# Turning the next tile's rows in the middle of a product, and an earlier routing of the first half

### What is the reference?

```python
def _moe_linear(x, router_w, expert_w):      # E = 8 experts, K = 2
    logits = x @ router_w.T
    vals, idx = jax.lax.top_k(logits, K)
    probs = jax.nn.softmax(vals, axis=-1)
    combine = jnp.einsum('tk,tke->te', probs, jax.nn.one_hot(idx, n_exp))
    for e in range(n_exp):
        out = out + combine[:, e:e + 1] * (x @ expert_w[e].T)

xt = layernorm(x + attention(layernorm(x)))  # 4096 x 256
g = _moe_linear(xt, router_gate, w_gate)     # 4096 x 1024
u = _moe_linear(xt, router_up, w_up)         # 4096 x 1024
inter = jax.nn.silu(g) * u
d = _moe_linear(inter, router_down, w_down)  # 4096 x 256
```

### What does the change do?

In every tile but the first, and but three of the down stage, `turn(g + 1)` moves from ahead of `product(g)` to between its halves, ahead of `turn_inner` where both stand there. The second eight early gate gathers come at every second tile instead of every third. Two gathers at the start of the down stage move ahead of the wait for the last stored products. In the last attention tiles VectorE makes the expert and token places and the first one-hots earlier, and TensorE adds the last batches of the table ahead of the last quarter of the projection.

```diff
 EARLY_H = {51 + 3 * n: n for n in range(HELD_H)}
-EARLY_H.update({116 + 3 * n: HELD_H + n for n in range(HELD_H)})
+EARLY_H.update({116 + 2 * n: HELD_H + n for n in range(HELD_H)})
...
             for s in range(2, AHEAD_DOWN):
                 gather_rows(DOWN.base + s)
+            for s in range(AHEAD_DOWN, AHEAD_DOWN + 2):
+                gather_rows(DOWN.base + s)
             products_stored(DOWN.base - 1)
             gather_products(HT)
-            gather_rows(DOWN.base + AHEAD_DOWN)
             gather_first(HT + 1, 1)
...
-                if s + AHEAD_DOWN < NT:
+                if s > 1 and s + AHEAD_DOWN < NT:
                     gather_rows(DOWN.base + s + AHEAD_DOWN)
...
-            def project(m, amid=None):
+            def project(m, behind={}):
                 pe.wait_ge(gated_ready.sem, gated_ready.after(m * KH + KH - 1))
-                for h in range(2):
-                    pe.wait_ge(proj_used.sem, proj_used.room(m * 2 + h))
-                    for s in (2 * h, 2 * h + 1):
-                        for c in range(KH):
...
-                    ins.then_inc(proj_mm.sem, 1)
-                    if h == 0 and amid is not None:
-                        amid()
+                for s in range(SUB):
+                    h = s // 2
+                    if s % 2 == 0:
+                        pe.wait_ge(proj_used.sem, proj_used.room(m * 2 + h))
+                    for c in range(KH):
...
+                    if s % 2 == 1:
+                        ins.then_inc(proj_mm.sem, 1)
+                    if s in behind:
+                        behind[s]()
...
-            project(M - 1, first_batches)
-            for b in range(2, BATCHES):
-                add_to_table(GATE_A, b, 3, 0)
+            def last_batches():
+                for b in range(2, BATCHES):
+                    add_to_table(GATE_A, b, 3, 0)
+
+            project(M - 1, {1: first_batches, 2: last_batches})
...
-            def beside(g, at, inner_at, first):
+            def beside(g, at, inner_at, first, turns):
+
+                def between():
+                    if turns:
+                        turn(g + 1)
+                    if at in inner_at:
+                        turn_inner(inner_at[at], first)
+
+                product(g, between)
                 if at in inner_at:
-                    product(g, lambda: turn_inner(inner_at[at], first))
                     inner_logits(inner_at[at], first)
-                else:
-                    product(g)
...
-                turn(g + 1)
-                beside(g, g, INNER_A, 1)
+                beside(g, g, INNER_A, 1, True)
...
-                if s + 1 < NT and s + 1 != SURE:
-                    turn(g + 1)
+                turns = s + 1 < NT and s + 1 != SURE
...
                 if s in (21, 22):
+                    turn(g + 1)
                     product(g, lambda: add_to_table(DOWN_B, 2 * (s - 21), 7, 0))
                 else:
-                    beside(g, s, INNER_DOWN, 5)
+                    beside(g, s, INNER_DOWN, 5, turns)
...
             take_ranks(GATE_A, 7, 0)
+            places_of_experts(GATE_A)
             projected_half(M - 2, xn_s[0], 0, xb_ready, xb_ready.after(M - 2))
-            places_of_experts(GATE_A)
+            places_of_tokens(GATE_A)
             projected_half(M - 2, xn_s[0], 1)
-            mixed_out(M - 1, 1, M // 2 - 1, {0: lambda: places_of_tokens(GATE_A)})
-            one_hots(GATE_A, 0)
+            mixed_out(M - 1, 1, M // 2 - 1, {0: lambda: one_hots(GATE_A, 0)})
             one_hots(GATE_A, 1)
```

More of the change, by code:

```diff
@@ L1219, in mix @@
                     ins.then_inc(mix_mm.sem, 1)
-            def project(m, amid=None):
+            def project(m, behind={}):
                 pe.wait_ge(gated_ready.sem, gated_ready.after(m * KH + KH - 1))
-                for h in range(2):
-                    pe.wait_ge(proj_used.sem, proj_used.room(m * 2 + h))
-                    for s in (2 * h, 2 * h + 1):
-                        for c in range(KH):
-                            ins = pe.matmul(bank[4 + h][:, (s % 2) * D:(s % 2 + 1) * D],
-                                            gated[c][:, s * P:(s + 1) * P], wo_sb[:, c, :], start=(c == 0),
-                                            stop=(c == KH - 1))
-                    ins.then_inc(proj_mm.sem, 1)
-                    if h == 0 and amid is not None:
-                        amid()
+                for s in range(SUB):
[3 more added lines that the diff above has]
+                    for c in range(KH):
+                        ins = pe.matmul(bank[4 + h][:, (s % 2) * D:(s % 2 + 1) * D],
+                                        gated[c][:, s * P:(s + 1) * P], wo_sb[:, c, :], start=(c == 0),
+                                        stop=(c == KH - 1))
+                    if s % 2 == 1:
+                        ins.then_inc(proj_mm.sem, 1)
+                    if s in behind:
+                        behind[s]()
             def turn_x2(m, *at):
```

### What did one profiled run look like?

How to read it: one execution, slowest core, us unless ns; L and a number is a source line. 1 busy time by engine, 2 the same in 40 slices (tenths; PEclk the granted TensorE clock), 3 DMA queues, 4 the chain that set the end, 5 groups by cost and what they waited for, 6 DMA issues and landing times.

```text
span 1306.0 us, 18704 instructions
## 1 busy us (share of the span) xinstructions
PE 1242.0 (95%) x5412; PEld 808.9 (62%) x5412; DVE 600.5 (46%) x1574; ACT 461.0 (35%) x818; POOL 450.4 (34%) x451
## 2 busy tenths in 40 slices
PE   5999999997999999999999999999789999999993
PEld 2545547886554444444455555544689988888882
DVE  6745333567555663223145445572356672113323
ACT  2434441330422222434244445543345632223322
POOL 3000021111322133433443444442577626444430
PEclk9999999999999999999999999999899999999997
DMA  7222264450876659796699999996899956576645
GB/s 228 97 97 96 102 269 165 158 225 19 303 277 228 250 198 312 268 367 244 246 411 403 419 405 402 358 350 253 333 387 383 356 214 202 156 276 181 178 134 209
DMA packets 96307, 331.67 MB, mean 254 GB/s; under 512 B 14144, under 2 KB 27328, under 8 KB 86368
## 3 DMA queue, kind: packets, MB, share of 16 engines
q0 software_dynamic: 38880, 132.28, 28.9%
q1 hardware_dynamic: 26368, 101.41, 21.0%
q10 hardware_dynamic: 30976, 96.90, 18.6%
HBM read 200.65 MB, written 129.89 MB: 253 GB/s over the span
## 4 chain that ended last, share of the span: by engine, by line
PE 87%; DMA 6%; DVE 3%; issue 2%; POOL 1%; ACT 1%; ACTq 0%; POOLq 0%; DVEq 0%; SPq 0%
PE bank L1339 51%; PE bank L1313 7%; PE bank L1155 4%; PE bank L1161 4%; PE bank L1227 4%; DMA sorted<-arena 4%; PE bank L1357 3%; PE bank L1216 2%; PE bank L1213 2%; PE bank L1183 2%; PE bank L1350 2%; PE bank L1149 1%; PE bank L1136 1%; PE bank L1244 1%; DMA arena<-sorted,pos_up 1%
## 5 line engine op out<-in xcount | busy, mean ns | idle before, releaser
L1339 PE MATMUL bank<-arena 128*128 x2272 | 778.0, 488 | 4.1 <-issue 2.5
L1339 PEld LDWEIGHTS bank<-arena 128*128 128x128 f32 x2272 | 414.4, 191 | 228.8 <-issue 203.5
L1883 DVE COPY arena<-bank 128x512 f32<-128x512 f32 x142 | 98.1, 691 | 278.5 <-PE bank L1339 186.3
L746 POOL DMA_INDIRECT arena<-x_d,ids x142 | 139.5, 982 | 231.9 <-PE bank L1313 136.4
L1017 ACT ACTIVATE arena<-bank 128x512 f32<-128x512 f32 x142 | 84.7, 597 | 322.8 <-PE bank L1339 246.7
L1313 PEld LDWEIGHTS bank<-ident,arena 128*128 128x128 f32 x852 | 104.9, 145 | 63.8 <-issue 56.6
L1313 PE MATMUL bank<-ident,arena 128*128 128x128 f32 x852 | 130.3, 276 | 7.4 <-DMA arena<-x_d,ids 5.3
L996 ACT ACTIVATE arena<-bank 128x256 f32<-128x256 f32 (+1 forms) x213 | 96.5, 453 | 103.7 <-PE bank L1313 102.3
L1964 DVE COPY arena<-bank 128x512 f32<-128x512 f32 x65 | 44.9, 691 | 146.3 <-PE bank L1313 145.5
L805 POOL DMA_INDIRECT y_d<-arena,slots x71 | 72.2, 1016 | 114.7 <-ACT arena L1011 108.0
L740 POOL DMA_INDIRECT arena<-inter_d,ids x71 | 72.1, 1016 | 57.9 <-DMA sorted<-arena 20.8
(11 more groups left out here) (239 smaller groups left out, 1218.7 us busy)
## 6 DMA issues: line engine op xcount, KB each, us to landing
sorted<-arena ACTq DMA_DIRECT2D x142, 512.0 KB, 6.1
arena<-in_w_gate SPq DMA_DIRECT2D x16, 1024.0 KB
arena<-in_w_up SPq DMA_DIRECT2D x16, 1024.0 KB
inter_d<-arena ACTq DMA_DIRECT2D x32, 512.0 KB, 7.9
gate_d<-arena SPq DMA_DIRECT2D x8, 1024.0 KB, 3.9
v_d<-arena SPq DMA_DIRECT2D x8, 1024.0 KB, 3.9
arena<-gate_d SPq DMA_DIRECT2D x8, 1024.0 KB, 4.8
arena<-v_d SPq DMA_DIRECT2D x8, 1024.0 KB, 6.8
```

Of the source, the lines that this page charges most:

```text
L746: pool.indirect_dma_start(rows_in[b], None, x2_d[0:known, :], indexed(ids[r][:, s:s + 1]))\
L1339: ins = pe.matmul(bank[4 + 2 * (g % 2) + h][:, 0:w], rows_t[g % 2][:, k * P:(k + 1) * P], w_sb_all[:, ds(slab * SLAB + (k * width + h * w) ...
L1883: dve.tensor_copy(y_s[g % Y_SLOTS][:, 512:1024], bank[5 + 2 * (g % 2)][:, :])\
```

### What were the times without the change?

| | before |
|---|---|
| median of three runs | 1312.69 us (1311.1 to 1313.22) |
| the profiled execution's own time | 1307.76 us |
| span of its profile | 1306.0 us |
| TensorE busy | 1242.0 us (95%) |
| VectorE, ScalarE, GpSimd busy | 600.5, 461.0, 450.4 us |
| mean granted TensorE clock | 0.986 |
| chain that ended last: TensorE, DMA, VectorE | 87%, 6%, 3% |

### Did it help?

Slower: a run takes 1.8% more time than it did.

The changed kernel takes 1336.43 us (median of 4 runs, 1334.71 to 1337.24) against 1312.2 us: 24.2 us more, a ratio of 1.0184 with a 95% interval from 1.0167 to 1.02.

A forecast was written before the change was run, and what follows sets the result against it. The prediction took TensorE, busy 95% of the span, to set the time from about 330 us on. It summed 1312.7 + 21 - 5.5 to about 1328 us and predicted 1327 us, range 1315 to 1333 us.

The forecast's parts named there:

- the main cause: Gate and up stages, first 16 token tiles: ScalarE's scaling starts at about 2.5 us instead of 0.5 us, delaying TensorE's inner-tile turn.
- the side: Whole kernel: predicted slower with chance 0.84, against faster 0.11 and within 0.2% 0.05.
- TensorE has almost no idle time that the middle turn could remove: From about 330 us on: TensorE is 95% busy, so turning rows inside a product removes no TensorE work.
- Its size, 2.0 and 0.7 us a tile, 21 us in all: Inner tiles of the first half: about 2.0 us added on eight odd tiles, 0.7 us on eight even, about 21 us.
- The denser early gathers: Second eight early gate gathers, at every second tile instead of every third: the prediction gave them no term or size.
- The earlier routing, a gain of 2.5 us: First half's routing done earlier: about 2.5 us gained from the 4.8 us wait for the first gathered rows.
- The reordered gathers of the down stage, a gain of 3 us: Start of the down stage: perhaps 3 us gained from its waits (4.0 us for the logits' copy) and the border.
- The strongest way to the other side, a chain that is absorbed: ScalarE no longer collides with product copies, absorbing the chain's later start; only gains remain, about 1307 us; faster 0.11.
- the forecast gain of 5.5 us: Gains subtracted in the forecast's sum: about 2.5 us from earlier routing and perhaps 3 us from the down stage's reordered gathers.

### Why the prediction had the main cause and the side right and the size wrong

The forecast was 1327 us, 1315 to 1333 us, slower; measured were 1336.43 us, 24.2 us more than before. Two things made the loss: at the 16 inner tiles of the first half TensorE waited for a result whose making now starts later (15.5 us when this alone was done to the kernel before), and at the last of these tiles its gathers stood in GpSimd's queue behind an early gather that waited (9.0 us, given back when only the order was changed). Point by point:

- **TensorE has almost no idle time that the middle turn could remove.** Right by the times. Turning the rows in the middle of the product throughout, and changing nothing else, took 1328.27 us, and doing it only on the 16 tiles ahead of an inner tile of the first half 1327.96 us: on the other tiles it moves nothing that the times show.
- **The main cause: an inner tile's chain starts after the copy of the turned rows.** Right, and the larger part of the loss. The chain is ScalarE's scaling of the gathered outputs, then VectorE's sums and last multiply, for which TensorE's turn of the inner tile waits. In ScalarE's program the scaling stands behind the copy of the turned rows, so the later turn held it back: it started 2.5 us after the product's start instead of 0.5 us, and at odd tiles VectorE's multiply ended 7.5 us after it, both as forecast. The kernel before with the middle turn on only the 16 tiles lost 15.5 us, with 16 waits of 17.0 us in all where there had been one of 0.67 us; the changed kernel with these 16 turns put back fell from 1336.43 to 1316.7 us.
- **Its size, 2.0 and 0.7 us a tile, 21 us in all.** Too large: the waits are 1.71 us on odd and 0.44 us on even tiles. The term was mis-sized by 5.5 us: 15.5 us measured. What was off in it is when TensorE wants the result: taken as 5.5 us after the product's start, it is 5.8 us (667.85 to 673.68 us by the trace). A turn that used to stand ahead of that product now stands inside this stretch (669.65 to 669.87 us), which the working left out.
- **The denser early gathers.** This is the step that failed: the prediction gave them no price. GpSimd's gathers, too, were issued in program order. The third of these eight gathers was moved up by two tiles, but it waits for VectorE's sum for the first of them, which stayed at its tile; the gathers of the last inner tile of the first half now stand behind it. GpSimd stood 17.24 us, TensorE waited 5.87 us at that tile, and four matmuls behind the wait took 3.62 us instead of 1.88 us. With the old spacing alone the changed kernel took 1325.79 us; with the new spacing but the inner tile's gathers issued ahead of the early one, 1327.47 us, 9.0 us less. A rival was the load of the denser gathers. The share of the 16 DMA engines that the profile prints is 1.01 from 845 to 857 us, but it is 1.01 there too with the other order, and 1.01 in the kernel before from 650 to 845 us. From the logits of inner tile 13 to those of 15 TensorE took 33.4 us in the changed kernel, 26.8 us with the same gathers in the other order and 26.1 us with the old spacing, so the order in the queue decides. The Trainium skill, "Trainium Kernel Development and Optimization", section "Key Constraints", says that DMAs issued from the different engines' queues all run on the same 16 DMA engines and interleave; no run here shows that by itself.
- **The earlier routing, a gain of 2.5 us.** It did not come. The first turn started 0.67 us earlier (323.15 against 323.82 us) and the first product 1.73 us, but the next routing's first matmuls started at 372.86 us against 372.89 us, and at 372.85 us in the kernel with the middle turn throughout and the old routing. In the new order TensorE waited 1.67 us for one-hots in the projection. Its wait of 0.76 us for VectorE in the third product goes with the middle turn: with the old routing it was 0.86 us.
- **The reordered gathers of the down stage, a gain of 3 us.** The size agrees with the trace, where the lag behind the kernel before fell by 3.3 us and the wait of 3.62 us for the logits' copy became one of 0.27 us. That the gathers did it is not shown: with the middle turn throughout and these gathers in their old order the wait was already down to 1.25 us.
- **The strongest way to the other side, a chain that is absorbed.** It did not happen: an odd tile's chain took 5.0 us both before and after, so no collision with the product copies had lengthened it before.

By runs, the two losses make 15.5 + 9.0 = 24.5 us, against 24.2 us measured. So close an agreement is luck, as the sizes are known only to a few us: put back in the changed kernel the turns gave 19.7 us and the old spacing 10.6 us, with the other loss already out 16.0 and 6.9 us. With both taken out the kernel took 1309.82 us, ratio 0.9986 with an interval from 0.9967 to 1.0004, so of the forecast gain of 5.5 us no more than 2.6 us shows by the medians. The forecast missed by 9.4 us, about what the gathers cost, and that is luck in part too: the 5.5 us too much for the chain and the 3 us or more of gains that did not come went opposite ways.

One part stays open. The profiled run of the changed kernel was 5.4 us behind ahead of the first inner tile, mainly by one wait of 3.02 us for ScalarE's copy, which stood behind a product copy that waited for its store slot, and by four matmuls behind that wait that took 3.62 us. Of the other kernels that turn in the middle up to there, the profiles of three show 0.8 us or less and of two 6.8 and 7.8 us, and four of these five have the same program up to there as the changed kernel (the fifth has the old routing, and is 0.8 us behind). So it differs between executions of the same program; what sets it was not tried.

### What carries over to other kernels?

- Where an engine works in program order, moving an operation on one engine later also moves everything that stands behind its consumer on the next one. Before moving it, list what follows in the consumer's program, not only what reads the result. Here the product did not mind the later rows; the inner tile, which does not read them at all, did.
- The same held for GpSimd's queue of gathers: issuing one earlier only helps if its buffer is free by then, and otherwise it holds up the ones behind it, here for 17.24 us. Put the transfer that is wanted sooner ahead, or keep the spacing.
- A bundle of small changes needs a price for each. The unpriced line here cost about 9 us.

### What did the runs show of the hardware that was not expected?

A wait of TensorE can cost more than its length, and the length alone did not tell when. Through the 1.71 us waits the granted clock stayed at 1.00 all the way from 654 to 857 us; after the 5.87 us wait it was at 0.50, that is 1.2 instead of 2.4 GHz, for the next 6 us (windows of the kernel after: stretch, us, busy of TensorE, its weight loads, VectorE, ScalarE and GpSimd, granted clock, DMA share, GB/s):

```profile
863.00:869.00 6.00, 5.70 (x16) 3.64 (x16) 2.32 (x4) 1.37 (x3) 1.98 (x3) 0.50 0.37 125
869.00:872.00 3.00, 3.00 (x18) 2.28 (x19) 1.17 (x7) 2.29 (x3) 1.80 (x2) 0.94 0.85 266
```

The turn of the inner tile took 1.97 instead of 1.09 us and the four matmuls behind it 3.62 instead of 1.88 us: 2.6 us in these two rows, on top of the wait. A wait of 3.02 us earlier in the same kernel was followed by the lower clock too (0.52 over the next 3.5 us), but in the kernel before a wait of 3.62 us left the clock up. TensorE's rows behind the wait in the kernel after, the window there, then the row of the kernel before:

```profile
586.14 3.62 PE L1344 MATMUL bank<-arena 128*128 x4 [3.02 <-ACT arena L997]
```

```profile
586.10:589.60 3.50, 3.46 (x5) 1.41 (x6) 1.89 (x2) 0.60 (x1) 1.00 (x2) 0.52 0.53 213
```

```profile
961.25 1.07 PE L1350 MATMUL bank<-ident,arena 128*128 128x128 f32 x8 [3.62 <-DVE lg L1916]
```

What decides between these two is not shown. The Trainium skill, "TensorE: Matmul & The Clock Gate", section "What's actually happening", gives the same two rates, 1.2 GHz when idle and 2.4 GHz when busy; the trace agrees with the granted 0.50 and 1.00.
